# Score matmuls of an attention kernel on 64 rows of the array, even and odd heads in different halves

**Trace summary.** How to read it: one execution, slowest core, us unless ns; L and a number is a source line. 1 busy time by engine, 2 the same in 40 slices (tenths; PEclk the granted TensorE clock), 3 DMA queues, 4 the chain that set the end, 5 groups by cost and what they waited for, 6 DMA issues and landing times. The chain is left out here.

```text
span 1636.6 us, 20800 instructions
## 1 busy us (share of the span) xinstructions
PE 1345.1 (82%) x7033; PEld 977.6 (60%) x7033; DVE 974.7 (60%) x1882; ACT 611.9 (37%) x1046; POOL 320.4 (20%) x200
## 2 busy tenths in 40 slices
PE   6468788888784998488898888859986998799998
PEld 1335454454443898355464544358885897789887
DVE  2757667576546655476666665465577446644545
ACT  1225455555554331244645455544321222122221
POOL 3405326254011310500001010110155002200000
PEclk9659889899896999779899998969987999899999
DMA  6031120211204000231213122030022000000000
GB/s 218 27 66 23 30 60 9 58 22 40 49 2 126 1 1 1 65 66 23 44 23 67 22 44 44 1 102 1 1 73 65 8 0 26 18 0 0 15 14 29
DMA packets 36258, 60.74 MB, mean 37 GB/s; under 512 B 4611, under 2 KB 19060, under 8 KB 36190
## 3 DMA queue, kind: packets, MB, share of 16 engines
q1 hardware_dynamic: 36190, 59.87, 14.2%
HBM read 28.67 MB, written 2.41 MB: 19 GB/s over the span
## 5 line engine op out<-in xcount | busy, mean ns | idle before, releaser
L841 DVE TENSOR_REDUCE neg_max_a<-ps_max 128x1 f32<-128x512 f32 x512 | 324.6, 682 | 112.9 <-PE ps_max L488 111.5
L674 ACT ACTIVATE probs_a<-ps_ring 128x512 f32<-128x512 f32 x512 | 282.5, 595 | 236.3 <-PE ps_ring L498 230.9
L1638 PE MATMUL ps_y<-W_m,HHI_m 128*128 128x288 f32 x1440 | 299.3, 301 | 38.7 <-DVE HLO_m L1530 38.5
L1622 PE MATMUL ps_h<-XS_m,W_m 128*128 (+3 forms) x1260 | 321.5, 400 | 4.9 <-DVE W_m L1458 4.9
L1390 ACT ACTIVATE G_m<-ps_h,b1T 128x512 f32<-128x512 f32 x180 | 123.2, 688 | 464.6 <-PE ps_h L1622 462.7
L498 PE MATMUL ps_ring<-STK 96*128 96x512 f32 x512 | 247.3, 486 | 55.7 <-DMA STK<-neg_max_rows_a 37.7
L1638 PEld LDWEIGHTS ps_y<-W_m,HHI_m 128*128 128x128 f32 x1440 | 242.3, 193 | 58.0 <-DVE HLO_m L1530 45.8
L1622 PEld LDWEIGHTS ps_h<-XS_m,W_m 128*128 128x128 f32 (+1 forms) x1260 | 233.8, 192 | 48.5 <-issue 5.3
L488 PE MATMUL ps_max<-STK 96*128 96x512 f32 x512 | 231.0, 462 | 0.2
L498 PEld LDWEIGHTS ps_ring<-STK 96*128 96x128 f32 x512 | 106.1, 208 | 202.2 <-ACT probs_a L674 128.0
L1528 DVE CAST HHI_m<-G_m 128x512 fp32r<-128x512 f32 x180 | 89.2, 495 | 230.5 <-ACT G_m L1390 230.3
(11 more groups left out here) (172 smaller groups left out, 1188.7 us busy)
## 6 DMA issues: line engine op xcount, KB each, us to landing
STK<-src_a SPq DMA_DIRECT2D x192, 144.0 KB
raw_m<-in_L_cond_w SPq DMA_DIRECT2D x18, 576.0 KB, 3.9
X<-in_x SPq DMA_DIRECT2D x1, 2304.0 KB, 15.4
gates<-mod_rows SPq DMA_DIRECT2D x4, 576.0 KB, 5.3
out<-X SPq DMA_DIRECT2D x4, 576.0 KB, 3.0
raw_m<-in_L_cond_w SPq DMA_DIRECT2D x14, 144.0 KB, 2.6
wm_s<-in_L_cond_w_mod SPq DMA_DIRECT2D x1, 1728.0 KB
wm_s<-in_L_cond_w_adaln SPq DMA_DIRECT2D x1, 1728.0 KB
```

Source lines behind the costliest of these rows:

```text
L674: act.activation(probs[:, i % 2, j, :], ps_ring[:, n % RING, :], ACT.Exp, scale=SCALE).then_inc(ring_done, 1)
L841: dve.reduce_max(neg_max[:, (n % HG) * TB + n // HG:(n % HG) * TB + n // HG + 1], ps_max[:, n % MAX_RING, :], AX, negate=True).then_inc(ma ...
L1622: mm = pe.matmul(ps_h[:, c % 3, :], W1[e % n_slots][0:r, w, P * c:P * c + P], XS[0:r, x, bass.ds(b * NB, NB)], start=(m == 0), stop=(m == ...
L1638: mm = pe.matmul(ps_y[:, k, 0:C], h[:, c % 3, cols], w2[:, w, c, :], start=(c == 0 and m == 0), stop=(c == NHC - 1 and m == 2))
```

**Starting point.**

| | before |
|---|---|
| median of 3 runs | 1636.16 us (1635.68 to 1637.11) |
| span of the profiled execution | 1636.6 us |
| TensorE (PE) busy | 1345.1 us, 82% |
| VectorE (DVE) busy | 974.7 us, 60% |
| ScalarE (ACT) busy | 611.9 us, 37% |
| granted TensorE clock, 110 to 470 us, stretches of 40 us | 0.83 to 0.96 of full speed |

**Reference program.**

```python
qkv = (xn @ w_qkv + b_qkv).reshape(B, N, 3, NH, HD).transpose(2, 0, 3, 1, 4)
q, k, v = (qkv[0], qkv[1], qkv[2])          # layer 0 normalises q and k per head
attn = softmax(einsum('bhqd,bhkd->bhqk', q, k) * HD ** (-0.5))
o = einsum('bhqk,bhkd->bhqd', attn, v)
```

**Modification.** The stack tile, 96 rows by 4 heads, becomes 128 rows by 2 slots: even heads lie in rows 0 to 63, odd heads in rows 64 to 127. Each score matmul contracts over 64 rows, in the half of its head. The order of the max scores becomes heads 1, 0, 3, 2, so that the max score behind an exp score is of the other half. Each DMA into a stack becomes two, one for each half, those of the row of maxima too; the column of the maxima follows the head.

```diff
+HALF_ROWS = P // 2
+SLOTS = HG // 2
+MAX_HEADS = (1, 0, 3, 2)
...
+        def stack_of(head):
+
+            at = HALF_ROWS * (head % 2)
+            return slice(at, at + HALF_ROWS), head // 2
...
             def max_scores(g, j, i):
 
-                pe.matmul(ps_max[:, (i * HG + j) % MAX_RING, :], STK[g][:, 0, j, P * i:P * i + P],
-                          STK[g][:, 1, j, :], start=True, stop=True).then_inc(max_full, 1)
+                rows, slot = stack_of(MAX_HEADS[j])
+                pe.matmul(ps_max[:, (i * HG + j) % MAX_RING, :], STK[g][rows, 0, slot, P * i:P * i + P],
+                          STK[g][rows, 1, slot, :], start=True, stop=True).then_inc(max_full, 1)
...
-                pe.matmul(ps_ring[:, n % RING, :], STK[g][:, 1, j, P * i:P * i + P],
-                          STK[g][:, 0, j, :], start=True, stop=True).then_inc(ring_full, 1)
+                rows, slot = stack_of(j)
+                pe.matmul(ps_ring[:, n % RING, :], STK[g][rows, 1, slot, P * i:P * i + P],
+                          STK[g][rows, 0, slot, :], start=True, stop=True).then_inc(ring_full, 1)
...
-                dve.reduce_max(neg_max[:, (n % HG) * TB + n // HG:(n % HG) * TB + n // HG + 1],
+                head = MAX_HEADS[n % HG]
+                at = (head % 2 * SLOTS + head // 2) * TB + n // HG
+                dve.reduce_max(neg_max[:, at:at + 1],
                                ps_max[:, n % MAX_RING, :], AX, negate=True).then_inc(max_done, 1)
...
                     for s_, part in enumerate(parts):
-                        sp.dma_start(f(STK[g][HD * at:HD * at + HD, s_, :, :]), f(src[:, part, :])
-                                     ).then_inc(loaded[g], 16)
+                        for h in range(2):
+                            to = HALF_ROWS * h + HD * at
+                            sp.dma_start(f(STK[g][to:to + HD, s_, :, :]), f(src[h:GC:2, part, :])
+                                         ).then_inc(loaded[g], 16)
+
+            def m_rows(g, rows, landed):
+
+                for h in range(2):
+                    at = HALF_ROWS * h + M_ROW
+                    sp.dma_start(f(STK[g][at:at + 1, 0, :, :]),
+                                 f(rows[SLOTS * TB * h:SLOTS * TB * h + SLOTS * TB, :])).then_inc(landed, 16)
...
-                S[f"STK{g}"] = sb(ctx, f"STK{g}_{l}", [KS_ROWS, 2, HG, NB], F32R)
+                S[f"STK{g}"] = sb(ctx, f"STK{g}_{l}", [P, 2, SLOTS, NB], F32R)
```

More of the change, by code:

```diff
@@ L28 @@
 EPS = 1e-6
-KS_ROWS = 96
 M_ROW = 3 * HD
+HALF_ROWS = P // 2
+SLOTS = HG // 2
+MAX_HEADS = (1, 0, 3, 2)
 def f(ap):
@@ L408, in attention @@
         LATE = 16 * (2 + L["E"])
-        FIRST_LOADS = 16 * 2 * len(PARTS)
-        LOADS = 16 * (2 * len(PARTS) + 1)
+        FIRST_LOADS = 16 * 4 * len(PARTS)
+        LOADS = FIRST_LOADS + 16 * 2
+        M_LOADS = 16 * 2
         SCORES = HG * TB
@@ L522, in batch @@
                     has_ahead = g < NG - 1 or prepares
-                    pe.wait_ge(m_loaded, b * (16 * NG) + (16 * g + 16))
+                    pe.wait_ge(m_loaded, b * (M_LOADS * NG) + (M_LOADS * g + M_LOADS))
                     for i in range(TB):
@@ L645, in max_rows @@
                 if not isinstance(n_groups, int) or n_groups >= 1:
-                    act.wait_ge(m_loaded, n_groups * 16)
+                    act.wait_ge(m_loaded, n_groups * M_LOADS)
                 act.wait_ge(ring_full, event + 1)
@@ L1111, in max_row @@
                 sp.sem_inc(parted, 1)
-                sp.dma_start(f(STK[g][M_ROW:M_ROW + 1, 0, :, :]), f(neg_max_rows[:, :])
-                             ).then_inc(m_loaded, 16)
+                m_rows(g, neg_max_rows, m_loaded)
             def batch(section, b):
@@ L1125, in batch @@
                     if prepares:
-                        sp.dma_start(f(STK[g][M_ROW:M_ROW + 1, 0, :, :]), f(zero_row[:, :])
-                                     ).then_inc(loaded[g], 16)
+                        m_rows(g, zero_row, loaded[g])
                 if prepares:
```

**Predicted.** No engine alone was taken to bound the attention stages; TensorE's bursts of other work let ScalarE and VectorE run dry. 1636 us - 40 for overlapped pairs + 12 for the row's transfers = 1608 us, range 1578 to 1645.

**After the run.** The edit cost 3.7% of the run time.

The changed kernel takes 1699.88 us (median of 4 runs, 1698.97 to 1701.17) against 1636.63 us before: the ratio is 1.0372, with a 95% interval of 1.0347 to 1.0397. It is 63 us slower, outside the range of the prediction.

What follows compares the result with a forecast made beforehand.

Steps and rivals of the forecast that it cites:

- The stack loads: Transfers into the stacks, doubled in number: priced at nothing to a few us, since they mostly run a group ahead.
- The row's second transfer: The row of maxima goes in two transfers of 0.56 us each; some 30 groups x 0.4 us add 12 us.
- The overlap of the two matmuls of a pair: Attention stages: both score matmuls of a pair run at once in different array halves, costing about 0.24 us a pair.
- Its worth: Of 120 us of TensorE time freed over 512 pairs, a third, 40 us, was to shorten the kernel.
- The lower clock: TensorE, idle more often, gets its lower clock more often; an alternative within the slower case of 1654 us, slower 0.26.
- The slow way of the prediction: Pairs don't overlap or TensorE's clock falls, leaving only the row's transfers, 32 x 0.56 us: 1654 us; slower 0.26.

**Why the prediction was wrong.**

The main cause of the slower time is the doubled number of transfers that fill the stacks of queries and keys. With the stack loads alone split in two, 12 of 72 KB for a group instead of 6 of 144 KB, and the array used as before, the kernel takes 1690.8 us instead of 1638.4: 52 of the 63 us. With the row of maxima split as well it takes 1697.9 us, and the changed kernel 1699.9 us.

- **The stack loads: the step that failed.** The prediction priced their doubled number "at nothing to a few us, since they mostly run a group ahead"; it cost 52 us. The loads do run ahead of the scores that read them, but the row of maxima that the very next exp scores need stands behind them on the same queue and goes out after them. A load holds the queue for 0.84 us at 144 KB (5.02 us for six) and 0.83 us at 72 KB (10.01 us for twelve), so twice the number is twice the time. In a group with loads the maxima were copied at 909.06 us and their row was issued at 913.79 us, when the loads had gone; before, it was issued 0.36 us after the copy began. Added up over the 32 groups, the time from that copy to the first exp score behind the row was 145 us before, 187 us with the stack loads alone split, 198 us with all transfers split and 204 us in the changed kernel: 42, 53 and 58 us more, in kernels that took 52, 59 and 63 us longer. The other way is the buffer src, from which the loads read: ScalarE waited 32.5 us for it before the change and 50.8 us with split loads alone. What each way costs by itself was not separated; no run put the row on another queue or ahead of the loads. The Trainium skill, "DMA: Bandwidth & Descriptors", section Rules for kernel authors, advises against two transfers to disjoint partition halves, since both use the same DMA engines, and for one transfer over all 128 partitions. The loads of the changed kernel are such pairs, of 18 rows in each half, and its time agrees with the advice. But the loads split by heads on the same rows, with no halves, cost 52 us as well; what the runs show as the reason is the time of issue and the wait behind it.

- **The row's second transfer: right, about in size.** The prediction took 12 us for it. With the matmuls on the whole array it cost 7 us (1690.8 to 1697.9), with the halves 10 us (1699.9 with two transfers, 1689.7 with one). Both figures hold the second transfer of the row of zeros too, which the prediction did not count.

- **The overlap of the two matmuls of a pair: the mechanism was right.** The prediction expected matmuls in different halves of the array to run at once. An exp score and the max score behind it start within 0.05 us of each other for 373 of the 512 exp scores, where they were 0.23 us apart or more.

- **Its worth: the second step that failed.** The prediction let a third of 120 us of freed TensorE time, 40 us, reach the end. Nothing did. With the same transfers and matmuls on the whole array the kernel takes 1697.9 us, with the halves 1699.9 us; the profile's busy time of TensorE fell between the two by 32 us (1351.9 to 1320.3), not by 120. In a group with loads the overlap brings the maxima 0.61 us sooner (5.46 instead of 6.07 us after the first load), and the row then waits for the queue to the same moment, 10.19 us after the first load; the exp scores begin 12.81 us after it in both. With that obstacle made small it is hardly better: with six loads of 72 KB for a group (the products of the high with the low parts left out) and one transfer for the row, the kernel with halves takes 1576.2 us and that with the whole array 1570.4 us, which their intervals don't tell apart, and its two attention stages take 2.3 us less of 653. In a batch at nearly full clock the halves saved 1.45 us of 82; 8 such batches would make, as an estimate, 12 us, not 40. In this pair of kernels TensorE waited longer for ScalarE to free a score buffer instead (174.7 us against 140.3 us before the weight loads of exp scores). The Trainium skill, "TensorEngine Tiling (Array Packing)", section PSUM Bottleneck, says that tiling speeds up TensorE and not the emptying of PSUM; these waits agree.

- **The lower clock: named as the way to a slower kernel, and real, but not the cause of the 63 us.** The mean granted clock fell from 0.896 to 0.862; with all transfers split and the whole array it was 0.885, so that part of the fall belongs to the transfers and part to the halves. In the two kernels with six loads of 72 KB it was 0.919 with the whole array and 0.895 with halves. There one batch of the first attention stage took 92.49 us at 0.92 with halves and 91.20 us at 0.98 without. How much of the overlap's gain the clock takes back, and how much the waits for ScalarE, was not separated.

- **The slow way of the prediction** said 1654 us, with no overlap and the row's transfers alone as the price. The overlap was there, though nothing of it reached the end, and the price was mostly that of the stack loads: the prediction looked for the cost in the right place, on the transfer queue, but put 18 us where 63 were measured, and counted the rows and not the loads.

**What to carry to other kernels.**

When a new layout splits transfers, count what they do to the queue that issues them, and look for a short, urgent transfer that stands behind them: it goes out only after them, although the long ones seem to have time. Where one small transfer is already among the top waits (37.7 us here), whatever is put ahead of it on its queue is likely to be paid for. And time freed on an engine counts only as far as the next one takes it up: with two score buffers and a reduction of 0.62 us for each score, a shorter matmul pair mostly waits.

**What the runs showed of the hardware that was not expected.**

- A stack load from SBUF to SBUF held the sync queue as long at half the bytes: 0.84 us each at 144 KB (six in 5.02 us), 0.83 us at 72 KB (twelve in 10.01 us; six in 4.97 us below). The row of maxima held it for 0.56 us.
- Bytes counted besides: with six loads of 72 KB a group the kernel on the whole array takes 1570.4 us, with six of 144 KB 1639.1 us. In the timeline the row's transfer took, from its issue to the exp score that waits for it, 870.84 - 866.12 = 4.72 us behind six loads of 144 KB, and behind six of 72 KB 2.89 us, as these lines show:

```profile
805.93 4.97 SPq L1108 DMA_DIRECT2D STK<-src_a  x6
...
812.33 0.56 SPq L1115 DMA_DIRECT2D STK<-neg_max_rows_a  x1
...
815.22 0.50 PE L498 MATMUL ps_ring<-STK 96*128 96x512 f32 x1
```

- Two matmuls in different halves of the array start at the same time, and the kernel that does so was granted a lower mean clock than the one with the same transfers on the whole array, in each of three pairs: 0.862 against 0.885 with all transfers split, 0.858 against 0.886 with the rows in one transfer, and 0.895 against 0.919 with six loads of 72 KB.
